# Attention with two heads per pass, one in each half of the array's rows, and three products per chunk

### What does this kernel compute?

```python
q = jnp.concatenate([q_content, q_rope], axis=-1)      # (2, 16, 1024, 48)
k = jnp.concatenate([k_content, k_rope], axis=-1)
scores = jnp.einsum('bhqd,bhkd->bhqk', q, k) * scale
scores = jnp.where(causal[None, None], scores, -jnp.inf)
attn = jax.nn.softmax(scores, axis=-1)
out = jnp.einsum('bhqk,bhkd->bhqd', attn, v)           # v: 16 per head
```

### What was edited?

Two neighbouring heads are handled together. Head a of a pair lies on rows 64a to 64a+47 of four operands (khi, klo, qhi, qlo), and each chunk has three products per head, in the order a=0, a=1 for each product; the two heads write two different banks. mxp and sc are now one buffer of two banks, so the chunk of one step is taken before the next is written. Keys and queries are transposed, taken by ACT and subtracted by DVE for both heads at once, and the exponential and the plain maximum handle both heads in one instruction. The copy of the high queries on POOL is gone, chunks of 128 columns are no longer widened to 256, and the negated maxima ride as two rows in the queries' transpose. The order of events is a new list for a pair, in two versions.

```diff
-        mxp = [ctx.enter_context(nc.psum_tensor(f"mxp{i}", [P, W], F32)) for i in range(2)]
-        sc = [ctx.enter_context(nc.psum_tensor(f"sc{i}", [P, W], F32)) for i in range(2)]
-        acc = ctx.enter_context(nc.psum_tensor("acc", [P, W], F32))
-        otr = ctx.enter_context(nc.psum_tensor("otr", [P, W], F32))
+        mxp = ctx.enter_context(nc.psum_tensor("mxp", [P, 2, W], F32))
+        sc = ctx.enter_context(nc.psum_tensor("sc", [P, 2, W], F32))
+        acc = ctx.enter_context(nc.psum_tensor("acc", [P, 2, W], F32))
...
-    order = """S2 S3 V0 X0 S4 T1 X1 L1 X2 S5 P0 X3 S6 V1 S7 X4 X5 P1 S8 X6 X7 S9 X8 X9
-               P2 S10 X10 X11 S11 V2 U0 M0 V3 K0 N0 N1 O0"""
+    """S2 A1 X0 a1 P0 S3 B1 X1 b1 X2 S4 P1 O0 X3 S5 X4 V0 S6 X5 P2 S7 X6 V1 S8 X7 P3 S9 X8 V2 S10 X9 P4 S11 X10
+       V3 X11 A0 a0 P5 V4 M0 B0 b0 N0 N1""",
...
+        def rows(a, extra=0):
+
+            return slice(a * LOW, a * LOW + HD + extra)
...
-                def maximum(hd, r, x):
+                def maximum(p, x):
...
-                    full = max(w, FULL)
-                    keys = kst[0:ROWS, r, ck * W:ck * W + full]
-                    pe.matmul(out[:, 0:full], qa[0:ROWS, r, q], keys, start=True, stop=False)
-                    pe.matmul(out[:, 0:full], qb[:, r, q], keys, start=False, stop=True).then_inc(max_ps, 1)
...
+                    if x > 0:
+                        pe.wait_ge(max_taken, 2 * (p * NC + x))
...
+                    keys = slice(ck * W, ck * W + w)
+                    for a in range(2):
+                        pe.matmul(mxp[:, a, 0:w], qhi[rows(a), r, q], khi[rows(a), r, keys], start=True, stop=False)
+                    for a in range(2):
+                        pe.matmul(mxp[:, a, 0:w], qhi[rows(a), r, q], klo[rows(a), r, keys], start=False, stop=False)
+                    for a in range(2):
+                        last = pe.matmul(mxp[:, a, 0:w], qlo[rows(a), r, q], khi[rows(a), r, keys], start=False, stop=True)
+                    last.then_inc(max_ps, 1)
...
-                    pe.matmul(out[:, left:W], kst[:, r, key], qa[:, r, q], start=True, stop=False)
-                    pe.matmul(out[:, left:W], kst[0:ROWS, r, key], qb[:, r, q], start=False, stop=True).then_inc(score_ps, 1)
...
+                    if p * NS + u > 0:
+                        pe.wait_ge(exp_done, p * NS + u)
...
+                    for a in range(2):
+                        pe.matmul(sc[:, a, lo:W], khi[rows(a, 2), r, key], qhi[rows(a, 2), r, q], start=True, stop=False)
+                    for a in range(2):
+                        pe.matmul(sc[:, a, lo:W], khi[rows(a), r, key], qlo[rows(a), r, q], start=False, stop=False)
+                    for a in range(2):
+                        last = pe.matmul(sc[:, a, lo:W], klo[rows(a), r, key], qhi[rows(a), r, q], start=False, stop=True)
+                    last.then_inc(score_ps, 1)
...
-                    act.activation(prob[:, u, lo:W], sc[u % 2][:, lo:W], ACT.Exp, scale=SCALE).then_inc(exp_done, 1)
+                    act.activation(prob[:, :, u, lo:W], sc[:, :, lo:W], ACT.Exp, scale=SCALE).then_inc(exp_done, 1)
...
-                    pool.tensor_tensor(qa[LOW:ROWS, r, cols], qa[0:HD, r, cols].bitcast(F32),
-                                       nothing[:].to_broadcast([HD, W]), ALU.add).then_inc(qa2_ready, 1)
...
+                        for a in range(2):
+                            dve.tensor_tensor_reduce(out=mxp[:, a, 0:w], in0=mxp[:, a, 0:w], in1=mask_qk[:, W - w:W], scale=1.0,
+                                                     scalar=LOWEST, op0=ALU.add, op1=ALU.max,
+                                                     accum_out=pmax[:, ck, a, t:t + 1]).then_inc(max_taken, 1)
                     else:
-                        dve.tensor_reduce(row, mxp[x % 2][:, 0:w], AX.X, ALU.max).then_inc(max_taken, 1)
+                        dve.tensor_reduce(pmax[:, ck, :, t], mxp[:, :, 0:w], AX.X, ALU.max).then_inc(max_taken, 2)
```

More of the change, by code:

```diff
@@ L384, with slot @@
 ND = len(DIAGONAL)
-RAWS = BT
-TILES = ((0, 3), (3, 6), (6, 8), (8, 8))
-VALUES = ((0, 3), (3, 5), (5, 9), (9, NS))
+VALUES = ((0, 4), (4, 6), (6, 8), (8, 10), (10, NS))
 NV = len(VALUES)
-def slot(tiles):
-    first, after = tiles
-    order = """S2 S3 V0 X0 S4 T1 X1 L1 X2 S5 P0 X3 S6 V1 S7 X4 X5 P1 S8 X6 X7 S9 X8 X9
-               P2 S10 X10 X11 S11 V2 U0 M0 V3 K0 N0 N1 O0"""
-    for event in order.split():
-        what, i = event[0], int(event[1:])
[L405 to L420, removed]
+GROUP_OF = [v for v, (lo, hi) in enumerate(VALUES) for u in range(lo, hi)]
+PAIRS = J // 2
+NP = B * G * PAIRS
+ORDERS = (
+    """S2 A1 X0 a1 P0 S3 B1 X1 b1 X2 S4 P1 O0 X3 S5 X4 V0 S6 X5 P2 S7 X6 V1 S8 X7 P3 S9 X8 V2 S10 X9 P4 S11 X10
+       V3 X11 A0 a0 P5 V4 M0 B0 b0 N0 N1""",
+    """P6 S2 X0 P7 S3 X1 O0 S4 X2 X3 S5 A1 a1 V0 S6 B1 b1 X4 S7 X5 V1 S8 X6 S9 X7 V2 S10 X8 X9 S11 X10
+       V3 X11 A0 a0 V4 M0 B0 b0 N0 N1""",
+)
+def slot(p):
+    for event in ORDERS[p % PAIRS].split():
+        what, i = event[0], int(event[1:])
+        if p == NP - 1 and what in "ABabXMN":
+            continue
+        if p == NP - 2 and what in "ABab" and i == 0:
+            continue
+        if what == "P" and p // PAIRS == B * G - 1:
+            continue
+        if what == "O" and p == 0:
+            continue
+        yield what, i
 def attention(nc, k):
@@ L445, in attention @@
[L445 to L448, removed]
+        osb = sb("osb", [P, 2, 2 * P])
+        rcp = sb("rcp", [P, 2, BT])
+        khi, klo, qhi, qlo = (k[n] for n in ("khi", "klo", "qhi", "qlo"))
+        xn, qc, kv, vst, att, pmax = (k[n] for n in ("xn", "qc", "kv", "vst", "att", "pmax"))
         ident, mask_qk = k["ident"], k["mask_qk"]
@@ L477, in arrange @@
+        def rows(a, extra=0):
+            return slice(a * LOW, a * LOW + HD + extra)
+        def bank(n, t):
+            return prep[t % 2 if n == 0 else 0]
+        def arrange(eng, step, before, n, t, done):
+            u = t % 2
+            eng.wait_ge(raw_ready, n * BT + t + 1)
+            rope = raw[:, t, :].rearrange("p (h r) -> p h r", r=ROPE)
             cos = k["cos"][:, t:t + 1, :].to_broadcast([P, 2 * J, ROPE])
@@ L490, in _, with project @@
             def _(pe):
[L491 to L496, removed]
+                def project(n, t):
+                    if n > 0:
                         pe.wait_ge(raw_ready, n * BT + t)
+                    elif t >= 2:
+                        pe.wait_ge(raw_ready, t - 1)
                     out = bank(n, t)
+                    b, g = n // G, n % G
@@ L533, in turn_maxima, with turn_queries @@
-                def turn_maxima(hd, b, j):
-                    pe.wait_ge(mcol_ready, hd + 1)
+                def turn_queries(p, hh):
+                    pe.wait_ge(klo_ready, 2 * p + hh + 1)
+                    for i in range(4):
+                        last = pe.transpose(prep[1][0:PAIR_ROWS, i * P:(i + 1) * P], pair_columns(p, 4 * hh + i, 0), ident[:])
+                    last.then_inc(qk_turned, 1)
+                def maximum(p, x):
+                    t, ck, w = CH[x]
+                    r = p % 2
+                    pe.wait_ge(klo_ready, 2 * p + ck + 1)
+                    pe.wait_ge(qlo_ready, 2 * p + t // 4 + 1)
+                    if x > 0:
+                        pe.wait_ge(max_taken, 2 * (p * NC + x))
+                    elif p > 0:
+                        pe.wait_ge(mrow_ready, p)
+                        pe.wait_ge(mrow2_ready, p)
+                    q = slice(t * P, (t + 1) * P)
+                    keys = slice(ck * W, ck * W + w)
[6 more added lines that the diff above has]
+                    last.then_inc(max_ps, 1)
@@ L543, in score @@
                     c, kt, lo = ST[u]
+                    r = p % 2
                     if kt == 0:
[L545 to L549, removed]
-                    key = slice(kt * P, (kt + 1) * P)
-                    out = sc[u % 2]
@@ L605, in _ @@
-                head_start(pe, qk_turned, av_done, o_turned)
+                            pe.wait_ge(causal, p * ND + DIAGONAL.index(u) + 1)
+                        for a in range(2):
+                            for i in range(lo // P, 4):
+                                last = pe.matmul(acc[32 * i:32 * i + 32, a, c * P:(c + 1) * P], vst[:, n % 2, kt, j + a, :],
+                                                 prob[:, a, u, i * P:(i + 1) * P], start=(kt == 0), stop=(kt == 4 * c + i))
+                    last.then_inc(av_done, 1)
@@ L606, in _, with turn_output @@
+                def turn_output(p):
+                    pe.wait_ge(o_taken, p + 1)
+                    for a in range(2):
+                        for c in range(2):
+                            last = pe.transpose(acc[:, a, OUT + c * P:OUT + (c + 1) * P], osb[:, a, c * P:(c + 1) * P], ident[:])
+                    last.then_inc(o_turned, 1)
                 for t in range(BT):
-                    project(0, 0, 0, t)
+                    project(0, t)
```

(150 more changed lines are left out.)

307 lines of the change are left out of this document (81 added, 226 removed).

### Where does the old version spend its time?

How to read it: one execution, slowest core, us unless ns; L and a number is a source line. 1 busy time by engine, 2 the same in 40 slices (tenths; PEclk the granted TensorE clock), 3 DMA queues, 4 the chain that set the end, 5 groups by cost and what they waited for, 6 DMA issues and landing times. The chain is left out here.

```text
span 1014.5 us, 19524 instructions
## 1 busy us (share of the span) xinstructions
PE 926.2 (91%) x6790; PEld 736.9 (73%) x6790; DVE 598.0 (59%) x1509; ACT 446.3 (44%) x1014; POOL 324.2 (32%) x647
## 2 busy tenths in 40 slices
PE   5576899999999999999999999999697999999998
PEld 2455677777776776776776776667486888888887
DVE  2746466666666666566666666663867555555555
ACT  2222455455554554554554554544441332333232
POOL 2020454454454553553553563222410110111010
PEclk9677799999999999999999999999888999999999
DMA  8000000000000000000000000002001001010002
GB/s 237 1 0 1 1 1 2 2 2 1 2 2 1 2 1 2 1 1 2 1 1 2 1 2 2 1 1 76 0 1 63 1 1 63 0 62 0 0 0 83
DMA packets 16324, 15.80 MB, mean 16 GB/s; under 512 B 5488, under 2 KB 12912, under 8 KB 16240
## 3 DMA queue, kind: packets, MB, share of 16 engines
q1 hardware_dynamic: 16240, 14.69, 4.7%
HBM read 12.59 MB, written 2.10 MB: 14 GB/s over the span
## 5 line engine op out<-in xcount | busy, mean ns | idle before, releaser
L661 ACT ACTIVATE prob<-sc 128x512 f32<-128x512 f32 (+3 forms) x384 | 185.3, 492 | 157.9 <-PE sc L553 152.7
L530 PE MATMUL mxp<-kst,qa 112*128 112x512 f32 (+2 forms) x384 | 149.7, 393 | 21.4 <-DVE pmax L773 15.0
L770 DVE CUSTOM_DVE_ANT_0 mxp<-mxp,mask_qk 128x128 f32<-128x128 f32 (+3 forms) x256 | 125.8, 491 | 72.0 <-PE mxp L531 72.0
L552 PE MATMUL sc<-qa,kst 114*128 114x512 f32 (+2 forms) x384 | 151.5, 395 | 4.1 <-ACT prob L661 0.6
L773 DVE TENSOR_REDUCE pmax<-mxp 128x1 f32<-128x512 f32 x128 | 88.5, 691 | 97.1 <-PE mxp L531 97.1
L553 PE MATMUL sc<-qb,kst 112*128 112x512 f32 (+2 forms) x384 | 134.6, 351 | 0.0
L707 POOL TENSOR_TENSOR qa<-qa,nothing 48x512 fp32r<-48x512 f32 x64 | 66.2, 1035 | 210.0 <-ACT qa L647 210.0
L531 PE MATMUL mxp<-kst,qb 112*128 112x512 f32 (+2 forms) x384 | 133.2, 353 | 0.0
L530 PEld LDWEIGHTS mxp<-kst,qa 112*128 112x128 f32 x384 | 73.9, 192 | 64.2 <-issue 51.5
L565 PE MATMUL acc<-prob,vst 128*32 128x128 f32 x2304 | 111.5, 279 | 5.6 <-ACT prob L661 5.1
L1171 DVE TENSOR_TENSOR hm<-sg,pc 128x512 f32<-128x512 f32 x64 | 43.8, 687 | 117.6 <-ACT sg L1093 117.6
(11 more groups left out here) (181 smaller groups left out, 1710.7 us busy)
## 6 DMA issues: line engine op xcount, KB each, us to landing
gu<-in_guT SPq DMA_DIRECT2D x8, 512.0 KB, 4.9
xT<-in_xT SPq DMA_DIRECT2D x4, 512.0 KB, 8.1
xin<-in_x SPq DMA_DIRECT2D x4, 512.0 KB, 11.0
dn<-in_dnT SPq DMA_DIRECT2D x8, 256.0 KB, 5.1
out_h<-h SPq DMA_DIRECT2D x4, 512.0 KB, 2.9
wkr<-in_W_krope SPq DMA_DIRECT2D x1, 512.0 KB, 5.0
wqx<-in_W_qrope SPq DMA_DIRECT2D x1, 256.0 KB, 5.3
wo<-in_W_o SPq DMA_DIRECT2D x1, 256.0 KB, 2.8
```

The costliest lines, as they stand in the source:

```text
L530: pe.matmul(out[:, 0:full], qa[0:ROWS, r, q], keys, start=True, stop=False)
L552: pe.matmul(out[:, left:W], kst[:, r, key], qa[:, r, q], start=True, stop=False)
L661: act.activation(prob[:, u, lo:W], sc[u % 2][:, lo:W], ACT.Exp, scale=SCALE).then_inc(exp_done, 1)
L770: dve.tensor_tensor_reduce(out=mxp[x % 2][:, 0:w], in0=mxp[x % 2][:, 0:w], in1=mask_qk[:, W - w:W], scale=1.0, scalar=LOWEST, op0=ALU.add, ...
```

### How long did it take before?

| what | value |
|---|---|
| median of 3 runs | 1013.65 us (1009.97 to 1013.87) |
| the profiled execution's own time | 1016.34 us |
| its span in the trace | 1014.5 us |
| PE busy | 926.2 us (91%) |
| DVE busy | 598.0 us (59%) |
| ACT busy | 446.3 us (44%) |
| POOL busy | 324.2 us (32%) |
| 300 to 400 us: PE, DVE, ACT, POOL busy | 95.83, 62.94, 53.80, 46.58 us |
| granted PE clock, 200 to 700 us | 1.00 |
| exponential of 128x512 (ACT, L661), mean | 599 ns |
| low part of 48x512 (DVE, L759), mean | 693 ns |
| reading out a masked maximum (DVE, L770, 128x1), mean | 134 ns |

### Faster or slower?

The kernel now needs 15.3% more time.

The changed kernel takes 1168.63 us (median of 4 runs, 1166.05 to 1169.13) against 1013.76 us for the kernel before in the same comparison: a ratio of 1.1526, 95% interval 1.1486 to 1.1566. It is 15% slower.

What follows compares the result with a forecast made beforehand. Attention was taken as bound by PE's in-order queue, then by the single buffer: 26 + 2.5 + 5 = 33.5 us per pair instead of 37.5. Fifteen passes save 60 us, pipeline ends return 12: 965 us, between 915 and 1035.

Steps and rivals of the forecast that it cites:

- the forecast's 1035 us: Whole kernel: the upper end of the expected range, 915 to 1035 us, around a forecast of 965 us.
- the chain of single-buffered maxima steps: Attention's 12 maxima chunks per pair: the single buffer sets the pace, 1.25 us plain, 1.65 us masked, about 26 us.
- 2.5 us of other DVE work: Between a pair's maxima chunks: low parts and the division that DVE does add about 2.5 us.
- 5 us of tail: End of a pair's pass: output, maxima, their transposes and rows take about 5 us.
- Filling and draining the pipeline: Ends of attention: filling and draining with a pair instead of a head gives back about 12 us.
- The bet on the array: PE's products: if the array's halves stream together, six matmuls cost three; a full chunk falls from 0.92 to 0.69 us.
- The way to the slow side that the forecast named: PE's products: halves do not overlap, six cost six, about 42 us per pair, about 1110 us; chance of slower 0.20.
- 60 us were to be gained in 15 passes: Attention's fifteen full passes: 33.5 us per pair instead of 37.5 saves about 60 us.

### Why was the prediction wrong?

The forecast was 965 us, with a pair of heads at 33.5 us instead of 37.5 us. The kernel takes 1168.63 us, 155 us more than before and 204 us more than forecast.

**The main cause of the slowdown: PE lost its full clock, and the forecast had no term for it.** It priced every matmul at the full clock that the kernel before had from 200 to 700 us. After the change PE runs at 2.4 GHz only part of the time; the mean granted clock from 300 to 600 us is 0.79, and a pair takes 45.9 us. When unused matmuls on all 128 rows were put into PE's waits, with nothing else changed, the clock was 1.00 from 200 to 700 us and the kernel took 1085.7 us: 83 us less with 472 matmuls more. That is over half of the 155 us lost. The same is seen inside one run: with half of these matmuls, passes with the same work took 39.5 us at a clock of 1.00 and 45.1 us at 0.85.

**What brought the clock down: short waits, at least.** The scores and the maxima now have one buffer each, and in 400 us PE waited 68 us for DVE and ACT, never over 1.8 us at a time. Filling these waits brought the clock back. The kernel before, merely held to one buffer, fell from 1.00 to 0.85 of the clock and took 1370.63 us in its one execution, without a single 48-row product. The rows that PE's matmuls use made a difference among the fillers. Unused matmuls on 48 rows instead of 128, in the same places, left the clock at 0.94 and the kernel at 1120.6 us; half as many on 128 rows held 0.96 and 1103.9 us, although PE was busy less (271.0 of 300 us against 288.8). Whether the change's own 48-row products, two of which run at once, lower the clock beyond the waits is not shown: no run had these products with two buffers each. The Trainium skill, on the page "TensorE: Matmul & The Clock Gate", section "A second HAM failure mode: psum-queue depth-cycling", tells of a kernel whose PE idles briefly between groups of matmuls as PSUM banks are cycled, and whose clock swings between its two levels; this trace agrees (0.51 from 409 to 423 us, 1.00 from 423 to 442 us).

**The second error, and the larger part of the miss: a pass, which handles one pair, takes 40.4 us even at full clock, not 33.5.** Over 15 passes that is 104 of the 204 us; the lost clock is 82. With the clock held, the kernel's 1085.7 us is still slower than before and beyond the forecast's 1035 us. The forecast took the chain of single-buffered maxima steps as the pace: 26 us for 12 chunks, each starting 0.15 us after DVE's last maximum, plus 2.5 us of other DVE work and 5 us of tail. The chain itself was about right. In passes at full clock, with half of the unused matmuls, its 12 steps add up to 24.5 us, with 1.23 us for a plain maximum over both heads (forecast 1.25) and 1.40 us for a masked one (1.65).

What failed here is the step that almost nothing else would hold a chunk back. The list of events has two versions, used in turn, and so there are two kinds of pass. In them the 12 chunks took 30.3 and 31.7 us from the first product to the end of the last maximum: they started 5.8 and 7.2 us later in all than right behind the maximum before, where the forecast had 2.5 us. Most of that time PE was busy with other matmuls that stand ahead in its in-order queue. In the second kind 4.9 us of it lie ahead of one chunk, behind transposes, values and scores, and at last behind the low part of the queries that DVE had just made (start, duration, instruction):

```profile
355.99 0.69 DVE L746 TENSOR_TENSOR qlo<-prep,qhi 114x512 fp32r<-114x512 f32 x1 [2.67 <-ACT qhi L666]
...
356.78 0.50 PE L538 MATMUL mxp<-khi,qhi 48*128 48x512 f32 x2 [0.64 <-issue]
```

From the last maximum to the next pass's first chunk it took 10.0 and 8.1 to 8.9 us instead of 5. The forecast never added up PE's own work for a pair. PE was busy 39.34 and 36.65 us in one kind of pass with 21 and 10 unused matmuls, and 39.44 and 34.90 us in the other with 38 and 19. By that its own work is 34.2 and 30.4 us, an estimate from these four figures: about 32 us on average, which leaves almost no room for waits in 33.5 us.

Which order of events would give 33.5 us stays open. Putting the first chunk ahead of two scores made the stretch between passes about as short as forecast (5.8 and 4.7 us), but the 12 chunks took longer by as much (1088.1 against 1085.7 us). Moving three groups of value matmuls out of the middle left the pass at full clock at 41.2 us; shortening both hand-overs, the times that DVE and ACT take to empty the buffers, took 1.0 us off a pass at full clock, the maxima's alone 0.2 to 0.3 us. So no single wait sets the pass. That PE's own queue is close behind each of them is a reading of these figures, and no run tested it alone.

**The third: the ends.** Filling and draining the pipeline with a pair instead of a head was put at 12 us; it is 21.6 us (152.6 us of span less 131 us of longer passes).

**What was right.** The bet on the array held: two 512-wide products of 48 rows, one in each half, hold the queue 0.24 us together. The trace of before could show such overlap only for column groups. The Trainium skill's page "TensorE: Matmul & The Clock Gate", section "The mechanism", says that matmuls on tiles in different row groups overlap; this trace agrees (0.24 us for the two, where one 512-wide matmul held the queue 0.23 us before). The way to the slow side that the forecast named, halves that don't overlap, is not how it got slow; its 1110 us doesn't follow from its own 42 us per pair either, which by the forecast's other terms gives about 1093 us.

As a sum: 60 us were to be gained in 15 passes and 12 us lost at the ends. Instead the 15 passes lost about 82 us to the clock and 49 us to their length at full clock (40.4 less 37.15 us each), and the ends lost 21.6 us: 152.6 us between the two profiles.

### What carries over to other kernels?

A change that cuts PE's work can be slower if it opens gaps in PE's queue: before trusting a sum at full clock, ask whether PE will stay as densely busy, with as many rows, as when that clock was granted. Before taking one chain of waits for the pace, add up what the in-order queue itself has to do in a pass. Two buffers made into one turn overlap into waits of up to 1.8 us that no busy share shows as alarming (83% after, 91% before), while the clock row shows them at once. To price a suspected loss of clock, put unused matmuls into the waits: if the kernel gets faster with more work, the clock was the cost.

### What did the runs show of the hardware that was not expected?

- Fillers of 512 columns in the same places, 472 of them, gave a clock of 0.94 from 300 to 600 us and 1120.6 us on 48 rows, and 1.00 and 1085.7 us on 128 rows; half of the 128-row ones gave 0.96 and 1103.9 us with PE busy less than with the 48-row ones.
- The clock fell with gaps of no more than 1.8 us each in the changed kernel, and of no more than 1.0 us each in the kernel before, held to one buffer. There the fall was smaller (0.85 against 0.79) although PE was busy less (77% against 83%).
- From the second pass on, the clock fell into a rhythm with the work: passes of the two kinds took 45.0 to 45.1 and 47.1 to 47.4 us in turn.
- Leaving chunks of 128 columns narrow neither cost nor saved PE time: at full clock a pair of 128-wide products followed the one before after 0.11 us (428.85 to 428.96 us), a pair of 256-wide ones after 0.12 us (433.87 to 433.99 us), a pair of 512-wide ones after 0.24 us.
- The two halves of the rows did not keep to one order. The list has two 48-row fillers and then a pair's scores; in the trace two products of a score, L564 and L566, start ahead of the second filler, L591 (start, duration, instruction):

```profile
419.35 0.50 PE L591 MATMUL prep<-kv 48*128 48x512 f32 x1 [0.76 <-ACT vst L655]
419.36 0.39 PE L564 MATMUL sc<-qhi,khi 50*128 50x256 f32 x1
419.58 0.28 PE L566 MATMUL sc<-qlo,khi 48*128 48x256 f32 x1
419.69 0.39 PE L591 MATMUL prep<-kv 48*128 48x512 f32 x1
```
